# Graph convolution layers: the order of chunk stages on VectorE and ScalarE

## The diff under test

The stages due at an item were in the order of the chunks; now they are sorted by 2 × chunk + stage, the later chunk first at equal sums. For chunks two items apart that puts `scale` of chunk j+1 ahead of `conclude` of chunk j, and `scale_back` of j+1 ahead of `divide` of j. At the last item it interleaves the stages of the last three chunks. ScalarE did a chunk's activation, eviction and store together, chunk by chunk; now it goes by the same list, with the activation in stage 0, the eviction (or the last layer's normalization) in stage 2 and the store in stage 3. The operations and TensorE's order are the same.

```diff
                 self.due[min(begin + age, last)].append((age, j))
+
+        for due in self.due:
+            due.sort(key=lambda x: (2 * x[1] + x[0], -x[1]))
...
-            def store(layer, j):
+            def evict(layer, j):
                 act.wait_ge(projected, j + 2)
                 load_dinv(j + 2)
                 act.wait_ge(split, j * 3)
...
                 nc.scalar.activation(pieces[:, :, 0, :], g_rows[:, :, :], ACT.Copy).then_inc(first_piece, 1)
+
+            def store(layer, j):
                 act.wait_ge(split, j * 3 + 3)
                 act.dma_start(t_tables[(layer + 1) % 2][nodes_of(j), :].rearrange("(q p) n -> p q n", p=P),
                               pieces[:, :, :, :].rearrange("p q a n -> p q (a n)")).then_inc(t_stored, 16)
...
-            for layer in range(LAYERS):
+
+            def narrow(layer):
+                for due in plan.due:
+                    for age, j in due:
+                        if age == 0:
+                            rectify(layer, layer * NCHUNK + j)
+                        if age == 2:
+                            evict(layer, layer * NCHUNK + j) if layer < LAST else normalize(layer * NCHUNK + j)
+                        if age == 3 and layer < LAST:
+                            store(layer, layer * NCHUNK + j)
+
+            def whole(layer):
                 for j in range(layer * NCHUNK, (layer + 1) * NCHUNK):
                     rectify(layer, j)
-                    store(layer, j) if layer < LAST else normalize(j)
+                    if layer < LAST:
+                        evict(layer, j)
+                        store(layer, j)
+                    else:
+                        normalize(j)
+
+            def program(wide):
+                for layer in range(LAYERS):
+                    whole(layer) if wide else narrow(layer)
+
+            each_way(act, t["astray"], program)
```

## What the kernel has to compute

```python
h = relu(x @ lin0_w + lin0_b)
for l in range(3):
    hw = h @ conv_w[l]
    msg = hw[src] * norm[:, None]              # norm = dinv[src] * dinv[dst]
    agg = segment_sum(msg, dst) + conv_b[l]    # 200,000 edges and 12,500 loops
    h = relu(batch_norm(agg))
out = h @ lin1_w + lin1_b
x = layernorm(x + out)
```

## Baseline

| What | Value |
|---|---|
| median of 3 runs (lowest, highest) | 6040.11 us (6033.42, 6046.99) |
| profiled execution, its span | 6039.46 us, 6037.7 us |
| busy share: PE, DVE, ACT, POOL | 78%, 58%, 22%, 75% |
| second layer's gathers on GpSimd | from 4374.7 to 5177.6 us, one per 1.25 us |
| last gather's start to its sum's start, end of the last layer | 3.4 us (6015.27 to 6018.65) |
| TensorE's wait for `hs_c` before each `project`, 5119 to 5204 us | 3.74 to 5.88 us |
| `scale`, `rectify`, `scale_back` | 0.68, 0.81, 0.69 us |
| `project`: pr and pc | 2.08 and 1.9 us, 3.8 us in all |
| `conclude`; eviction, two activations | 0.69; 0.60 and 0.63 us |
| `divide`, three operations | 0.62, 0.43, 0.69 us |
| store's landing, last one of a layer | 2.60 us |

### Its profile

One profiled execution on the slowest core, in us unless ns is written; L12 is line 12 of the kernel. 1 busy time (PEld: TensorE's weight loads), 2 busy tenths in 40 slices (PEclk: granted clock), 3 DMA queues, 4 the chain that ended last, 5 costly groups with the idle time before them and its releaser, 6 DMA issues. The chain is left out here.

```text
span 6037.7 us, 98222 instructions
## 1 busy us (share of the span) xinstructions
PE 4679.7 (78%) x30022; PEld 2966.7 (49%) x30022; DVE 3527.5 (58%) x11940; ACT 1319.1 (22%) x2738; POOL 4501.4 (75%) x3602
## 2 busy tenths in 40 slices
PE   3777767777777777777774779998689998798995
PEld 2555545555555555555553435444344444444443
DVE  4787778778777888887884933233423233422234
ACT  0122223333333333333332510000100001000002
POOL 2788877888888888888885457777577777577776
PEclk7999999889888999998997989999899999899996
DMA  8566666666777777676776868777577777577775
GB/s 312 98 113 115 111 123 122 130 126 131 128 141 136 140 136 147 134 143 133 145 141 142 256 223 287 259 276 240 187 241 263 269 260 239 178 265 275 263 267 150
DMA packets 754253, 1123.84 MB, mean 186 GB/s; under 512 B 110383, under 2 KB 636848, under 8 KB 729597
## 3 DMA queue, kind: packets, MB, share of 16 engines
q0 software_dynamic: 321856, 316.86, 30.8%
q1 hardware_dynamic: 272628, 609.56, 30.7%
q10 hardware_dynamic: 159306, 191.59, 9.3%
HBM read 821.75 MB, written 295.91 MB: 185 GB/s over the span
## 5 line engine op out<-in xcount | busy, mean ns | idle before, releaser
L890 POOL DMA_INDIRECT sums<-total,target x1568 | 2530.9, 1614 | 557.7 <-issue 350.3
L1322 POOL DMA_INDIRECT c_rows<-t_table,src_all x1896 | 1828.8, 965 | 694.6 <-issue 616.5
L1477 PE MATMUL c_dense<-c_a_part,c_t_part 128*128 128x512 bf16 x7938 | 1768.0, 383 | 28.8 <-DMA c_t_part<-t_table 28.8
L783 PE MATMUL ps_a<-key_at,low_at 128*128 128x448 bf16 x4346 | 930.8, 359 | 607.1 <-ACT a_out L840 410.4
L1477 PEld LDWEIGHTS c_dense<-c_a_part,c_t_part 128*128 128x128 bf16 x7938 | 774.6, 99 | 963.6 <-issue 85.1
L783 PEld LDWEIGHTS ps_a<-key_at,low_at 128*128 128x128 bf16 x4346 | 404.7, 103 | 1080.3 <-issue 581.4
L1361 DVE TENSOR_TENSOR acc<-acc,c_dense 128x512 f32<-128x512 f32 x189 | 130.1, 688 | 1298.1 <-PE c_dense L1477 1298.1
L712 DVE TENSOR_SCALAR key_at<-iota_k,key_all 128x784 bf16<-128x784 f16 x2173 | 830.7, 438 | 0.0
L752 PE MATMUL ps_rows<-mixed_w,mixed 128*128 128x128 f32 x3136 | 652.5, 292 | 186.3 <-DVE pick L671 186.3
L840 ACT ACTIVATE a_out<-ps_a 128x448 bf16<-128x448 f32 (+1 forms) x1152 | 509.9, 494 | 968.6 <-PE ps_a L783 968.6
L709 DVE TENSOR_TENSOR low_at<-iota_b,low_all 128x384 bf16<-128x384 bf16 (+3 forms) x679 | 395.5, 582 | 438.4 <-PE ps_a L783 249.9
(11 more groups left out here) (180 smaller groups left out, 3473.1 us busy)
## 6 DMA issues: line engine op xcount, KB each, us to landing
c_a_part<-a_matrix SPq DMA_DIRECT2D x189, 1792.0 KB, 8.3
a_matrix<-a_out ACTq DMA_DIRECT2D x72, 1568.0 KB, 6.6
index_b<-index SPq DMA_DIRECT2D x196, 512.0 KB
mixed<-in_attrT SPq DMA_DIRECT2D x196, 256.0 KB
c_rows<-t_table,src_all POOLq DMA_INDIRECT x1896
c_t_part<-t_table SPq DMA_DIRECT2D x21, 1344.0 KB, 14.3
part<-sums SPq DMA_DIRECT2D x100, 258.0 KB, 6.0
sums<-total,target POOLq DMA_INDIRECT x1568
```

Of the source, the lines that this page charges most:

```text
L783: last = nc.tensor.matmul(ps_a[g][:, :, :].rearrange("p a w -> p (a w)"), low_at[:, j % 2, q, :], key_at[:, j % 2, q, bank[0] * plan.part: ...
L890: pool.indirect_dma_start(sums[k], bass.IndirectOffsetOnAxis(ap=target[:, b, q:q + 1], axis=0), total[:, b, q, :], None, compute_op=ALU.ad ...
L1322: pool.indirect_dma_start(rows[:, m % RING, q, :], None, t_tables[layer % 2], bass.IndirectOffsetOnAxis(ap=src_all[:, at], axis=0)).then_i ...
L1477: last = nc.tensor.matmul(ps_d[U % 2][:, :].rearrange("f (k d) -> f k d", d=NODES_A), t_part[:, G % 2, h, piece * FEATURES:(piece + 1) * F ...
```

## A guess before measuring

GpSimd's gathers were taken to set the layers' length, so only the ends could shrink: each layer end from about 36 to 21.6 us, 6040 - 29 - 3.4 = 6008 us, range 5999 to 6022.

## Timing with the edit

New time over old: 0.993, so faster.

The kernel after took 6003.39 us (median of 4 runs, 5995.09 to 6011.0), the kernel before 6043.55 us on the same occasions (median of 4 runs, the three told above among them). The ratio is 0.993, with a 95% interval of 0.9914 to 0.9945: faster by 0.7%, or 40 us.

A forecast was written before the change was run, and what follows sets the result against it.

The forecast's parts named there:

- GpSimd's gathers set the pace, and only the ends can give anything.: In the layers: gathers run without buffer waits; GpSimd stands still only at the two layer ends, 72.7 us in two waits.
- The slower outcome that was feared: In the layers: TensorE sets the length, 1.5 us more on each of 45 closely spaced chunks, about 6107 us; slower 0.02.
- TensorE catches up, about 7 us at each end.: Before a layer's last sum: hs_c ready in time, TensorE level with the gathers before the end; gain about 7 us.
- Last sum to next gather in 18.3 us instead of 25.9.: At each layer end: re-ordered stages, summed by their durations, take 18.3 us from last sum to GpSimd's start; gain 7.5.
- 3.4 us at the end of the last layer, as the last project no longer stands behind the normalization before it.: Last layer's end: last chunk's sum can start at 6026.8 instead of 6030.28, once the normalization before leaves hs_c; gain 3.4 us.
- the first term: At each layer end: TensorE no longer late at the last sum; gain about 7 us.

## Afterwards

### Why the prediction was right

It said 6008 us (5999 to 6022), and 6003.39 us was measured; of the 40 us gained it had 32.

The main cause of the outcome is that GpSimd, whose gathers set the length of the layers, stands still for 39.7 us at the two layer ends instead of 72.7, while it waits for the last chunks' stores; the end of the last layer gives 3.3 us more. Two things shorten that wait, and the runs tell them apart. (The engines go through a list of items, each a group of gathered rows or a dense unit to be added up; all stages of the last chunks that are left over fall to the last item.)

- **TensorE is no longer late.** Before, ScalarE's order put the activation of chunk j+1 behind the store of chunk j, `hs_c`, the tile that a project reads, came late, and TensorE waited 3.7 to 5.9 us before each project near a layer's end; the last sum of the second layer started 10.1 us after the last gather had ended. In the kernel after it starts 1.6 us after. With ScalarE's stages separate and nothing sorted it was 1.8 us, GpSimd's two waits were 25.98 and 25.96 us, 20.7 us less in all, and the kernel took 6013.65 us (17 to 32 us less than the kernel before).
- **The last chunks overlap.** At the last item the stages of three chunks meet. Interleaved, the last project starts 5.0 us after the one before it, where it was 9.65. With only the last two chunks interleaved, and ScalarE chunk by chunk ahead of them, the two waits were 32.2 and 32.4 us and the last layer's end 3.3 us shorter, 11.4 us in all; that kernel took 6019.34 us (8 to 23 us less).

The two alone give 20.5 us (the first one's end of the last layer was 0.3 us longer) and 11.4, together 31.9 of the 36.3 us that the whole change takes off the three ends. By the waits, most of the rest is one place, which neither of the two runs had: with separate stages and nothing sorted, `divide` of one chunk still stands ahead of `scale_back` of the next at the last item, and the last project but one waits 2.9 us for it; in the whole change it waits 1.15 us, which over two ends would be 3.6 us. No run changes that pair alone.

The steps of the prediction:

- *GpSimd's gathers set the pace, and only the ends can give anything.* Right: the three runs of gathers took 2408.8 us before and 2408.6 after. That they never waited for a buffer was not quite so: there were eight such waits before, 5.4 us in all, the longest 2.4 us at 5136.83, when TensorE was behind by all of the seven groups of gathers that GpSimd can be ahead of it. By the layer's end it had made up all but 10.1 us of that. The slower outcome that was feared, with TensorE setting the length and 1.5 us more per chunk, did not come; TensorE's wait for `hs_c` fell from 132.3 to 28.6 us in all.
- *TensorE catches up, about 7 us at each end.* Right in kind, mis-sized: it was 8.5 us at the second end (10.1 to 1.6). The term took the 3.4 us between the start of the last layer's last gather and its sum for the least that there can be; it was 2.5 us here (5156.74 to 5159.26). And it counted them to 5181, as from that gather's end, where from its start (5176.67) they lead to 5180.1.
- *Last sum to next gather in 18.3 us instead of 25.9.* 18.3 us was measured, but by two errors that cancel, and the exact number is luck. The last project was put at 3.8 us and took 2.0 (5167.04 to 5169.05), with TensorE at its higher clock (granted clock 1.00 in that stretch, 0.54 in the project before it, which took 3.6 us). From that project's end to the end of the eviction 1.7 us were put down, and it took 3.7 (5169.05 to 5172.73): the eviction may not write its tiles until `divide` of the chunk before has read one and the store of the chunk before has landed from the other. It stood behind that store's issue (0.37 us at 5169.34) and then waited 1.20 us for its landing, until 5172.10. That dependence was overlooked. It also means that the faster project gained next to nothing: with 3.8 us it would have ended at 5170.84, and a load's issue and the first half of the eviction, some 1.1 us by these rows, would still have been over at about 5172.0, before the store had landed (an estimate).
- *3.4 us at the end of the last layer, as the last project no longer stands behind the normalization before it.* It was 3.3, and the last chunk's sum waits for that normalization, as was said.
- The sum of the terms was 32.4 us; the same places gave 36.3 in the profile, and the 3.9 us between are for the most part the first term, 1.5 us too small at each end. The other 4 us between the two profiles lie ahead of the layers, where nothing was changed.

The code sorts every item's stages, but nearly all that sorting gives comes from the last item: with that item alone sorted the kernel took 6005.16 us (ratio 0.995) and GpSimd stood still for 20.1 us at each end, against 19.8 with all of them sorted; with all but that item sorted it took 6013.12 us (ratio 0.9961) and stood still for 26.1 and 26.3 us, no better than 6013.65 us and 26.0 with nothing sorted.

### What to carry to other kernels

When one engine's queue sets the pace, ask how late the others are when its last piece comes in: a lag that costs nothing for 800 us is paid in full at the point where the queue must wait for them all. On an engine that works in program order, a stage that waits for another engine (here the store, which waits for VectorE's `divide`) should not stand ahead of one whose input is ready and for which others wait. Look for steps of the schedule where several units of work fall due together, as at the last item here: chunk-by-chunk order makes a serial chain there. With ScalarE's stages separate in both, sorting that one list took the stretches behind the last gathers from 73.7 us in all to 58.8.

### What the runs showed of the hardware

A wait of TensorE can cost more than its length. TensorE's timeline in the dense stretch of the second layer, before (start us, us, operation, in brackets the idle time before it):

```profile
5089.64 2.08 PE L1224 MATMUL c_pr<-conv,c_hs_c 128*128 128x128 f32 x8 [3.77 <-DVE c_hs_c L1376]
5091.51 1.58 PE L1225 MATMUL c_pc<-c_hs_c,conv 128*128 128x512 f32 x2
```

And after:

```profile
5062.69 1.16 PE L1227 MATMUL c_pr<-conv,c_hs_c 128*128 128x128 f32 x8 [0.58 <-DVE c_hs_c L1379]
5063.68 1.02 PE L1228 MATMUL c_pc<-c_hs_c,conv 128*128 128x512 f32 x2
```

After a wait of 3.77 us the project's two groups took 2.08 and 1.58 us; after 0.58 us the same groups took 1.16 and 1.02. The granted clock was 0.50 of full speed in the slow first group (5089.64 to 5091.50), which is the lower level, 1.2 GHz, and 1.00 in both fast groups (5062.69 to 5064.70), which is 2.4 GHz. From one such project to the next it is 17.2 us before (5072.46 to 5089.64) and 12.5 after (5050.16 to 5062.69): 3.2 us of the 4.7 are the wait, and the other 1.4 are the project itself, 3.45 us, most of it at the lower clock, against 2.01. The Trainium skill ("TensorE: Matmul & The Clock Gate", Part 1) says that the throttled clock is the default state and that activity releases it; these rows agree.

The length of the wait alone does not tell the clock. With separate stages and nothing sorted the wait in the dense stretch was 2.3 us and the first group mostly 1.16 us long, but in the kernel after a group behind a wait of 2.40 us took 2.08 us, and with only the last item sorted one behind 3.69 us took 1.16.

In the kernel before, these 1.4 us for each project were a part of what made TensorE late; no run tells what it would have been with the waits and the higher clock together. In the kernels with separate stages TensorE caught up before the layer's end.
